# Layer 1's entry: low parts of the second round's first four projections placed between the first probabilities, value copies between the exponentials

## The diff under test

On VectorE the low parts of the first four tiles of round 1 (tiles 0 to 3) no longer follow the ten steps of the probabilities of blocks 0 and 1: they are interleaved with them, one after steps 1, 3, 6 and 8. The first piece of round 0, with its two statistics and three decode steps, then has no low parts. On ScalarE the four value copies come behind the exponentials 0 and 1, then exponential 2, the high part of tile 0, exponential 3, and the high parts of tiles 1 to 3. The instructions themselves and the orders on TensorE and GpSimd stay as they are.

```diff
--- before.py
+++ after.py
@@ -1789,13 +1789,19 @@
                 act.sem_inc(s_xhi, 2)
                 act.sem_inc(s_qkhi, NM)
                 x_high(1)
-                for j in range(NB):
+                for j in (0, 1):
                     exponentials(0, j)
+                value_rows(0)
+                exponentials(0, 2)
+                queries_keys_high(1, chunk(0)[:1])
+                exponentials(0, 3)
+                queries_keys_high(1, chunk(0)[1:])
 
                 def round_(g, last):
-                    value_rows(g)
+                    if g:
+                        value_rows(g)
                     for c in range(CHUNKS):
-                        if not last:
+                        if not last and (g or c):
                             queries_keys_high(g + 1, chunk(c))
                         if c < NB:
                             outputs_hi(g, c)
@@ -1927,7 +1933,8 @@
                 scores_shifted(0, (0, 1))
                 x_low(1)
                 scores_shifted(0, (2, 3))
-                probabilities(0, (0, 1))
+                tiles_second = queries_keys_low(1)
+                interleave(chain(softmax_b(0, 0), softmax_b(0, 1)), 2 * SMB, tiles_second, QK)
 
                 def add(g, t):
                     dve.wait_ge(s_out, 2 * g + t + 1)
@@ -1951,7 +1958,7 @@
                 def round_(g, last):
                     tiles = iter(()) if last else queries_keys_low(g + 1)
                     if g == 0:
-                        tiles, last_rows = queries_keys_low(1), statistics(3)
+                        tiles, last_rows = tiles_second, statistics(3)
 
                     for c in range(NB):
                         main, steps = iter(()), 0
@@ -1961,7 +1968,8 @@
                             main, steps = chain(main, softmax_b(g, c + 1)), steps + SMB
                         if g == 0:
                             main, steps = chain(main, islice(last_rows, 2)), steps + 2
-                        interleave(chain(main, dq.decode(dve, NU2 * g + c, c % 2)), steps + DEC, tiles, 0 if last else QK)
+                        ready = last or not (g or c)
+                        interleave(chain(main, dq.decode(dve, NU2 * g + c, c % 2)), steps + DEC, tiles, 0 if ready else QK)
                     interleave(outputs_lo(g, NB - 1), OC, tiles, 0 if last else QK)
                     if g == 1:
                         next_statistics()
```

## The program it belongs to

```python
def _L1_attn_ref(x, w_qkv, w_proj):
    NUM_HEADS, NUM_KV_HEADS, HEAD_DIM = 16, 4, 128
    Q_PER_GROUP = NUM_HEADS // NUM_KV_HEADS
    GROUP_SIZE = (Q_PER_GROUP + 2) * HEAD_DIM
    s, b, _ = x.shape
    qkv = jnp.einsum('sbh,ph->sbp', x, w_qkv)
    qkv = qkv.reshape(s, b, NUM_KV_HEADS, GROUP_SIZE)
    q = qkv[..., :Q_PER_GROUP * HEAD_DIM].reshape(s, b, NUM_HEADS, HEAD_DIM)
    k = qkv[..., Q_PER_GROUP * HEAD_DIM:(Q_PER_GROUP + 1) * HEAD_DIM]
    v = qkv[..., (Q_PER_GROUP + 1) * HEAD_DIM:]
    ...
    scores = jnp.einsum('bhsd,bhtd->bhst', q, k) * scale
    attn = jax.nn.softmax(scores, axis=-1)
    out = jnp.einsum('bhst,bhtd->bhsd', attn, v)
    ...
    return jnp.einsum('sbe,he->sbh', out, w_proj)

# in reference(), x is 4 x 512 x 256
x = x + _L1_attn_ref(_layernorm(x, axis=-1), L1_attn_w_qkv, L1_attn_w_proj)
```

## Where the time went without the edit

| | |
|---|---|
| median of three runs | 1131.18 us (1128.58 to 1131.61) |
| profiled execution, its own time | 1136.18 us |
| span of its profile | 1134.5 us |
| TensorE matmul busy | 991.3 us (87%) |
| VectorE busy | 838.7 us (74%) |
| ScalarE busy | 506.4 us (45%) |
| GpSimd busy | 296.1 us (26%) |
| mean granted TensorE clock | 0.937 of full speed |

### Profiler output for the unedited kernel

One profiled execution on the slowest core, in us unless ns is written; L12 is line 12 of the kernel. 1 busy time (PEld: TensorE's weight loads), 2 busy tenths in 40 slices (PEclk: granted clock), 3 DMA queues, 4 the chain that ended last, 5 costly groups with the idle time before them and its releaser, 6 DMA issues. The chain is left out here.

```text
span 1134.5 us, 20003 instructions
## 1 busy us (share of the span) xinstructions
PE 991.3 (87%) x6960; PEld 581.7 (51%) x6960; DVE 838.7 (74%) x1558; ACT 506.4 (45%) x996; POOL 296.1 (26%) x330
## 2 busy tenths in 40 slices
PE   3798989797779869598797999999978999999997
PEld 1444545454446435354343475665756556555564
DVE  4777676650989999999998875858563777767766
ACT  2154545354476375665543524325121444444443
POOL 3243434441231422422441311303144300000000
PEclk9699999998989879788889899999979999999999
DMA  7522121200101001001000000101011000000000
GB/s 201 98 77 91 61 92 59 76 2 1 47 0 47 1 1 47 0 0 47 1 1 20 23 17 10 30 5 34 9 39 39 11 1 19 1 18 0 19 1 19
DMA packets 37087, 35.87 MB, mean 32 GB/s; under 512 B 8584, under 2 KB 33416, under 8 KB 37008
## 3 DMA queue, kind: packets, MB, share of 16 engines
q1 hardware_dynamic: 36048, 34.05, 10.6%
q10 hardware_dynamic: 960, 0.79, 0.5%
HBM read 27.28 MB, written 6.29 MB: 30 GB/s over the span
## 5 line engine op out<-in xcount | busy, mean ns | idle before, releaser
L920 DVE TENSOR_REDUCE bm<-ps 128x4 f32<-128x512 f32 x160 | 102.1, 684 | 31.3 <-PE ps L640 29.7
L819 ACT ACTIVATE pt<-ps 128x1024 f32<-128x1024 f32 (+1 forms) x96 | 82.0, 881 | 73.6 <-PE ps L716 73.0
L2134 ACT ACTIVATE g<-ps 128x512 f32<-128x512 f32 x64 | 38.2, 597 | 134.8 <-PE ps L2081 107.5
L2184 DVE SCALAR_TENSOR_TENSOR g<-g,ps 128x512 f32<-128x512 f32 x64 | 43.9, 687 | 55.0 <-ACT g L2134 54.8
L636 PE MATMUL ps<-ks,qs 96*128 96x512 bf16 (+3 forms) x256 | 68.4, 322 | 9.8 <-DMA ks<-scratch_k 5.5
L1268 ACT ACTIVATE far<-far 128x256 f32<-128x256 f32 x128 | 51.5, 403 | 57.0 <-DVE far L1388 57.0
L583 POOL TENSOR_SCALAR_AFFINE_SELECT pt<-pt 128x256 f32<-128x256 f32 (+1 forms) x96 | 47.2, 497 | 111.9 <-ACT pt L819 111.4
L1638 PE MATMUL ps<-wp_hi,oT_hi 128*128 128x256 bf16 x256 | 71.2, 278 | 5.4 <-DVE oT_lo L1869 5.4
L2097 PE MATMUL ps<-ew_hi,it_hi 128*128 128x256 bf16 x256 | 69.8, 273 | 6.1 <-DVE it_lo L2200 6.1
L173 POOL TENSOR_TENSOR mag_w<-stage 128x512 f32<-128x512 fp8e4 x24 | 26.4, 1101 | 178.6 <-DVE stage L160 178.6
L1638 PE MATMUL ps<-wp_hi,oT_lo 128*128 128x256 bf16 x256 | 71.1, 278 | 0.0
(11 more groups left out here) (292 smaller groups left out, 2808.3 us busy)
## 6 DMA issues: line engine op xcount, KB each, us to landing
qs<-scratch_q SPq DMA_DIRECT2D x64, 64.0 KB, 2.6
ks<-scratch_k SPq DMA_DIRECT2D x52, 64.0 KB, 2.5
q_next<-in_w_qkv SPq DMA_DIRECT2D x4, 768.0 KB, 5.1
X<-in_x SPq DMA_DIRECT2D x4, 512.0 KB, 6.8
w_next<-in_router_w SPq DMA_DIRECT2D x4, 512.0 KB, 3.9
w_next<-in_expert_w SPq DMA_DIRECT2D x4, 512.0 KB, 4.8
p_next<-in_w_proj SPq DMA_DIRECT2D x4, 512.0 KB, 6.0
out<-X SPq DMA_DIRECT2D x8, 256.0 KB, 2.3
```

Of the source, the lines that this page charges most:

```text
L819: act.activation(pt[kt][:, heads[0]:heads[-1] + 1, :], src, ACT.Exp).then_inc(s_exp, 1)
L920: ins = dve.tensor_reduce(bm[:, 2 * g + i // 5, 4 * (i % 5):4 * (i % 5) + 4], src.rearrange("p (k q) -> p k q", k=4), AX_X, ALU.max)
```

## On the chip

Run time stayed within half a per cent, down by 0.46%.

The kernel after takes 1127.11 us (median of 13 runs, 1125.32 to 1129.71) beside 1131.74 us of the kernel before (13 runs, 1128.58 to 1136.06): ratio 0.9954, 95% interval 0.9941 to 0.9966. That is 0.46% faster, 5.2 us of 1131.74, with an interval of 3.8 to 6.7 us.

What follows compares the result with a forecast made beforehand. VectorE, busy 20.12 of 20.50 us from 634.50 to 655.00, was taken to set the pace, so only its waits counted: 1131.2 - 5.1 = 1126.1 us, between 1123.3 and 1129.0.

Steps and rivals of the forecast that it cites:

- this costs twice, by the wait and by the clock: Round 1, TensorE after tiles 0 and 1: 4.98 us waiting, then eleven matmuls at 1.2 GHz, some 2.2 us more.
- TensorE frees 6.3 us: TensorE in round 1: 4.1 us less waiting plus 2.2 us from keeping the full clock.
- its three waits, 5.08 us: VectorE's waits in round 1 for high parts of tiles computed late, 2.44 + 1.38 + 1.26 us, were to vanish.
- TensorE waits about 0.9 us instead of 4.98: TensorE's wait for the first low part of round 1, with that part starting near 620.2 us.
- gives back a microsecond at tile 7: TensorE in round 1: tile 7 waits for the low part of tile 4, losing about a microsecond.
- One or two further stretches at 1.2 GHz: Later rounds, strongest way to no gain: each 4.5 us slow stretch gives 2.2 us back; two give 1130.5 us.
- All that follows starts about 5 us sooner: Everything behind round 0's outputs, hanging on TensorE and VectorE, starts about 5 us sooner; nothing at a fixed time absorbs it.

## Afterwards

### Why the prediction was right

The forecast was 1126.1 us, 5.1 us below the kernel before, because VectorE's waits vanish; measured were 1127.11 us, and 0.46% or 5.2 us (3.8 to 6.7) below runs of the kernel before taken beside it. That 5.1 and 5.2 agree to 0.1 us is luck, as the interval is 2.9 us wide and the part of the trace that the change touches became 5.78 us shorter.

The main cause of the outcome: every query or key tile that TensorE computes lies in a PSUM bank until ScalarE has copied its bf16 high part out and VectorE has made the low part, the rest. The second round's third query tile reuses the bank of the first and may start only when VectorE has made the first low part; that part stood behind ten steps of probabilities, and its high part behind four exponentials and four value copies. Moving it on both engines cut TensorE's wait from 4.98 to 0.55 us, kept its clock up, and so removed the waits of VectorE that this delay caused later. On VectorE's timeline the stretch from the first step of the probabilities to the normalisation of round 2 (called the stretch) fell from 40.57 to 34.79 us, 5.78 us. Neither half does it: ScalarE's new order alone left the stretch at 40.47 us, VectorE's alone brought 38.83 us, 1.74 us of the 5.78.

Point by point:

- TensorE waits for the first low part, and this costs twice, by the wait and by the clock: right. With the wait of the kernel before filled by twenty matmuls that do nothing useful, the wait ended at the same moment but the granted clock stayed at 1.00 instead of 0.50, and the stretch lost 2.18 us; the forecast had 2.2 us for it, on TensorE. That leaves 3.6 us of the change's 5.78 for making the low parts earlier: 3.11 us of waits that VectorE still had in that kernel and that are gone after, and 0.5 us explained below. The clock's part is not specific to that kernel: with VectorE's order alone, where TensorE waited 3.27 us and ran slow as well, filling the wait gave 1.34 us. The Trainium skill, TensorE: Matmul & The Clock Gate, section "Wait — 56ns, not 53.3ns?", gives start to start times of 426.7 ns for 512 columns at 1.2 GHz and 215.7 ns at 2.4 GHz. The traces agree, with 0.43 and 0.22 us.
- TensorE frees 6.3 us, but VectorE sets the pace behind it, so the gain is its three waits, 5.08 us: right in kind. TensorE ended the fourth tile 6.6 us earlier in the stretch (its last matmul starts 9.86 us into it before and 3.26 us after). 1.3 us of matmuls added to the third chunk of the kernel after changed the stretch by -0.02 us, 1.2 us of work added on VectorE by +1.17 us. The waits before add up to 2.44 + 1.38 + 0.20 + 1.26 = 5.28 us up to the low part of the fifth tile, and all four are gone. A fifth wait, 1.14 us near the end of the stretch, is there before and after. The 0.20 us, before an output's low part, was left out of the forecast (kernel before, VectorE):

```profile
631.95 0.69 DVE L1869 TENSOR_TENSOR oT_lo<-ps,oT_hi 128x512 bf16<-128x512 f32 x1 [0.20 <-ACT oT_hi L1787]
```

- The size was 0.7 us short: 5.1 forecast, 5.78 in the stretch. 0.2 us are the wait left out. The other 0.5 us were nowhere in the forecast: VectorE's busy time in the stretch fell from 33.51 to 33.06 us with the same 77 operations. The ten steps of the probabilities took 624.23 - 619.96 = 4.27 us alone and 621.78 - 615.52 = 6.26 us with four low parts between them, 0.50 us for each on average, where a low part between other work takes 0.60 us. It fills the gap between two steps that depend on each other. That is 0.4 of the 0.5 us. The last 0.1 us belongs to the waits: one of 1.26 us by its row took 1.36 us, since the operation before it lasts 0.69 us but delays the next by only 0.60 us where nothing waits.
- TensorE waits about 0.9 us instead of 4.98, and gives back a microsecond at tile 7: both too large, 0.55 and 0.18 us were measured. Neither moved the end, as VectorE sets it.
- One or two further stretches at 1.2 GHz could take the gain back: not seen. The clock in the stretch is 1.00, and the 473.5 us behind it are 0.5 us shorter than before. Other parts of the kernel differ between executions on their own account: with the same instructions, the mixture of experts of layer 0 took 349.5 us in the profile before and 346.3 us in the one after.
- All that follows starts about 5 us sooner, with nothing at a fixed time to eat that up: right, as the 473.5 us behind the stretch show.

One thing stays open in part. The kernel with the wait filled gained 2.18 us in the stretch and 5.1 us (3.1 to 7.0) in its time. Filling the wait in VectorE's order alone gave a total gain of 3.08 us in the stretch and 2.6 us (0.9 to 4.4) in time, with nothing gained behind the stretch, so a lasting effect of the clock is not shown. The executions themselves explain part of it. The time of the kernel before goes with the mean granted clock of the execution: 20 executions at 0.937 took 1135.4 us on average, 15 at 0.941 took 1132.6 us, six at 0.946 took 1129.6 us. Of the ten executions with the wait filled six had 0.947 or more, and the filling itself accounts for only about 0.003 of that (an estimate: 0.92 to 1.00 in 40 us of 1133). At the same clock by a straight line through 59 executions of the kernel before, and with such a share taken off, the gains are about 3.2 us for the filled wait, 1.6 us for VectorE's order alone, 2.2 us for that with its wait filled and 6.0 us for the whole change, each with a standard error of up to 0.3 us (estimates). They lie within 1 us of the stretches: 2.18, 1.74, 3.08 and 5.78 us. What makes the last microsecond of the filled wait, and what sets the clock of an execution ahead of the stretch, is not settled.

### What to carry to other kernels

When a PSUM bank is reused, the copy that frees it should be early on every engine that touches it: moving it on ScalarE alone gave 0.10 us of the 5.78, and moving it on VectorE alone gave 1.74 us and left VectorE waiting 2.62 us in another place. Price a wait of TensorE by what the next engine in the chain gets back, not by TensorE's own idle time and slow matmuls: here 6.6 us on TensorE were worth 5.28 us of waits on VectorE. And for changes of half a per cent, compare one stretch of the trace between two landmarks: the stretch repeated within 0.1 us in the two pairs of kernels where an edit had no effect on it (40.57 and 40.47, 34.79 and 34.77 us), while runs of one kernel spread over 7 us. The Trainium skill, Perfetto Trace Analysis, section "Optimization Strategy", advises to find the gaps on the limiting engine and what releases them, and then to make that dependency start sooner; in this trace the gaps of VectorE led to TensorE, and from there back to VectorE's own order.

### What the runs showed of the hardware that I had not expected

A low part (a subtraction of 128x512 elements) placed between two steps of VectorE that depend on each other cost 0.50 us on average instead of 0.60 us. The rows say how: a step that depends on the one before starts 0.04 us behind its end (619.96 + 0.21, then 620.21 in the kernel before), while an independent one starts 0.08 us ahead of it (615.52 + 0.21, then 615.65 in the kernel after). These are the rows of the kernel before:

```profile
619.96 0.21 DVE L1844 TENSOR_REDUCE sm<-four 128x16 f32<-128x64 f32 x1
620.21 0.25 DVE L1847 RECIPROCAL sm<-sm 128x16 f32<-128x16 f32 x1
```
